# Row tiles reloaded whole, a slot list turned one tile sooner, and finer waits ahead of a down product

## The chip, the core and the metric

The kernel runs on one core of one Trainium2 chip. The core has a matrix engine (TensorE, PE in the profile, with its weight loads shown as PEld), a vector engine (VectorE, DVE), a scalar engine (ScalarE, ACT), GpSimd (POOL) and a sync engine that issues DMAs (SyncE, SP). Each engine works through its own instruction list in order and waits on semaphores. The metric is the device time of one execution in microseconds; the runs before have a median of 1178.56 us.

## The reference, cut to what matters

2048 tokens of width 512 pass two gated blocks. The first picks one of four feed-forward experts by token id. The second is a mixture of 64 experts with top 6 of 64, group limited, capacity 192, plus one shared expert.

```python
x = x + tanh(g_xattn) * xattn(layernorm(x), token_ids, ctx)
h = layernorm(x)                                  # 2048 x 512
scores = softmax(h @ gate_weight.T)               # 2048 x 64, the "logits"
topk_w, topk_i = top_k(scores kept to the 3 best of 8 groups, 6)
slot = topk_i * 192 + min(rank within the expert, 191)
buf[slot] = h[token]
out = (silu(buf @ Wg) * (buf @ Wu)) @ Wd          # per expert, 192 slots
y = sum(out[slot] * topk_w)
shared = silu(h @ Sg.T) * (h @ Su.T) @ Sd.T       # inner width 704
x = x + tanh(g_ffn) * (y + shared)
```

## The kernel before, in words

The program is written out by hand, engine by engine; there is no scheduler. It has three stages.

**Stage A**, to about 155 us, is the first block, one tile of 128 tokens after another. Its results x1 and h (the normalised rows) are scattered by GpSimd to a DRAM tensor `x1_rows` of 2048 rows, x1 in the first 512 columns and h in the second 512. When the last scatter has landed, SP loads h back into the SBUF tile `rows` as 16 token tiles of 128 partitions by 512 columns: the first four tiles by L374, the other twelve by L376 in three loads of four tiles (1 MB each). Behind these two loads of `xrow` (1 MB each, L383) stand on the same queue.

**Routing front, 155 to 197 us.** PE turns h so that the 512 channels lie on partitions: `turnB(c)`, c = 0..3, does four token tiles in 16 transposes (L1403), for each channel block k of 128 its four tiles, into PSUM bank k. ACT copies each bank to `hTf` (L635). `logit(c)` multiplies the four blocks with the gate weights (L1411; the trace counts each of its four matmuls twice). DVE copies the result to `lgT` (L1006), `turn_logits(c)` turns it back (L1419) and DVE keeps it (L1009). `turn_group(0, 0)` turns two tiles of `xrow` for the shared expert (L1431). A run of 40 matmuls on the identity (`keep_warm`, L1314) stands ahead of all that.

**Stage B, 197 to 404 us,** is the shared expert, in eight groups of 256 tokens, one `stepB(g)` each. PE does six gate and up products `gate_up(m)` (L1305 to L1307), ACT and DVE make from each the activation tile `actB[m]`, a high part (L661) and a low part (L1185, which counts up `s_blo`), PE turns the next group, and `down` multiplies with the down weights: 15 matmuls (five K-tiles of 128 by three) for each of two token tiles (L1453), then 4 for the last K-tile of 64 (L1459). In the first three groups DVE does the routing arithmetic in the gaps between its own steps: the lists `gaps[0..2]`. In group 1 PE does `count()` (L1478) after its third gate product, on the prefix sums `pre` of DVE. The slot numbers come in group 2, and GpSimd then scatters token ids to `slot_token` in 96 indirect DMAs (L536). When all have landed SP loads `slot_list` (L424). In the last group PE turns it (L1515) ahead of the sixth gate product, DVE copies it (L1144) and makes the row indices `gtok` (L1151), and GpSimd gathers the rows of experts 0 and 1 into `xg` (L548). PE turns expert 0's rows (`turn_x`, L1508) between the two token tiles of the last `down`.

**Stage C, 404 to about 1140 us,** runs the 64 experts (L1565, L1567, L1582). PE goes from one expert to the next, with weights loaded, and split by ACT and DVE, ahead.

Of the kernel before, what the change touches and what calls it, by code (L numbers as in the profile page):

```python
# [28 lines left out]
P = 128  # L29
# [9 lines left out]
T, H = 2048, 512  # L39
KH = H // P  # L40
# [34 lines left out]
def build(nc, x, tid, ctxT, g_x, g_f, gateT, wgu, wdA, wdB, sgu, sdA, sdB, out):  # L75
# [6 lines left out]
    with ctx:  # L82
        def sem(name):
            return ctx.enter_context(nc.semaphore(name))
# [20 lines left out]
        ident = keep("ident", [P, P], F32)  # L105
# [24 lines left out]
        rows = sb("rows", [P, NTOK, RW], F32, at=xs_at)[0]  # L130
# [118 lines left out]
        PS = ctx.enter_context(nc.psum_tensor("PS", [P, 8, H], F32))  # L249
# [23 lines left out]
        s_bn1, s_ag1, s_bn2, s_ag2 = sem("stats1"), sem("aggregate1"), sem("stats2"), sem("aggregate2")  # L273

        s_shhi, s_shlo = sem("shared_hi_ready"), sem("shared_lo_ready")
        s_h0 = [sem(f"h_first_loaded{k}") for k in range(KH)]
        s_hl = [None] + [sem(f"h_loaded{i}") for i in range(1, 4)]
        s_tB, s_hTf = sem("hB_turned"), sem("hTf_ready")
        s_lg, s_lgT, s_lgb, s_lgc = sem("logitsT_done"), sem("logitsT_kept"), sem("logits_turned"), sem("logits_kept")
# [66 lines left out]
        def _(sp):  # L346
# [23 lines left out]

            sp.wait_ge(s_x1s[0], 16 * ((NT + 1) // 2))
            sp.wait_ge(s_x1s[1], 16 * (NT // 2))
            for k in range(KH):
                sp.dma_start(rows[:, 0:4, k * P:(k + 1) * P], x1_tiled[:, 0:4, H + k * P:H + (k + 1) * P]).then_inc(s_h0[k], 16)  # L374
            for c in range(1, 4):
                sp.dma_start(rows[:, 4 * c:4 * c + 4, 0:H], x1_tiled[:, 4 * c:4 * c + 4, H:2 * H]).then_inc(s_hl[c], 16)  # L376

# [403 lines left out]
        def _(dve):  # L781
# [388 lines left out]
            def stepB(g, gp, more, routing=()):  # L1170
                for m in range(6):
                    n = 6 * g + m
                    if m < MSW:
                        dve.wait_ge(s_suB, n + 1)
                        if not isinstance(g, int) or n > 1:
                            dve.wait_ge(s_bhi, n - 1)
                        v.tensor_tensor(acB[:, m % 2, :], PS[:, 2 + m % 2, GN:2 * GN], suB[:, m % 2, :], ALU.mult).then_inc(s_acB, 1)  # L1177
                    else:
                        dve.wait_ge(s_suR, g + 1)
                        dve.wait_ge(s_bhi, n - 1)  # L1180
                        v.tensor_tensor(acB[MSR:P, m % 2, :], PS[MSR:P, 2 + m % 2, 0:GN], suB[MSR:P, m % 2, :], ALU.mult)
                        dve.wait_ge(s_suB, n + 1)
                        v.tensor_tensor(acB[0:MSR, m % 2, :], PS[MSR:P, 2 + m % 2, 0:GN], suB[0:MSR, m % 2, :], ALU.mult).then_inc(s_acB, 1)
                    dve.wait_ge(s_bhi, n + 1)
                    v.tensor_tensor(actB[:, 1, m, :], acB[:, m % 2, :], actB[:, 0, m, :].bitcast(F32),  # L1185
                                    ALU.subtract).then_inc(s_blo, 1)
                    if m < len(routing):
                        routing[m]()
                    if not more and m == 4:
                        slot_lists()  # L1190
                if more:
                    loB(g + 1, 1 - gp)
                    for step in routing[6:10]:
                        step()
                    residB(g, gp)
                    for step in routing[10:]:
                        step()
# [101 lines left out]
        def _(pe):  # L1299
# [91 lines left out]
            pe.wait_ge(s_h2lo, NT)  # L1391
            pe.wait_ge(s_ac, NT)

            def turnB(c):
                if c > 0:
                    pe.wait_ge(s_hl[c], 16)
                for k in range(KH):
                    if c == 0:
                        pe.wait_ge(s_h0[k], 16)
                    if c > 0:  # L1400
                        pe.wait_ge(s_hTf, KH * (c - 1) + k + 1)
                    for n in range(4):
                        last = nc.tensor.transpose(PS[:, k, n * P:(n + 1) * P], rows[:, 4 * c + n, k * P:(k + 1) * P], ident[:, :])  # L1403
                    last.then_inc(s_tB, 1)
# [17 lines left out]
            def turn_group(g, gp):  # L1422
                for q in range(GROUP):
                    if q == 0:
                        pe.wait_ge(s_xr[gp], (g - gp) * 8 + 16)
                    if isinstance(g, int) and g == 0:
                        pe.wait_ge(s_hTf, 4 * KH)
                    else:
                        pe.wait_ge(s_glo, GROUP * g + q - 1)
                    for k in range(KH):  # L1430
                        last = nc.tensor.transpose(PS[:, q, k * P:(k + 1) * P], xrow[:, gp, q, H + k * P:H + (k + 1) * P], ident[:, :])  # L1431
                    last.then_inc(s_tg2, 1)
# [16 lines left out]
            def down(g, gp, between=None):  # L1449
                def whole(q, m):  # L1450
                    lo = SGU + m * H
                    for pa, pb in ((0, 0), (0, 1), (1, 0)):
                        mm(PS[:, 4 + q, :], actB[:, pa, m, q * P:(q + 1) * P], sh_part(pb, lo, H),  # L1453
                           start=(m == 0 and pa == pb), stop=False)

                def rest(q):

                    for pa in range(2):
                        last = mm(PS[:, 4 + q, :], actB[:, pa, MSW, q * P:(q + 1) * P], sh_part(0, SGU + MSW * H, H),  # L1459
                                  start=False, stop=(pa == 1))  # L1460
                    return last
                pe.wait_ge(s_blo, 6 * g + 5)
                if not isinstance(g, int) or g > 0:
                    pe.wait_ge(s_res, GROUP * g)
                for q in range(GROUP):
                    for m in range(MSW):
                        whole(q, m)
                    if q == 0 and between is not None:
                        between()
                pe.wait_ge(s_blo, 6 * g + 6)  # L1470
                for q in range(GROUP):
                    rest(q).then_inc(s_dn, 1)
# [37 lines left out]

            def stepB(g, gp, more):
                for m in range(6):
                    if not more and m == 5:
                        pe.wait_ge(s_lc, 16)
                        nc.tensor.transpose(PS[0:HC, 0, 0:2 * E], slot_list[:, :], ident[:, :]).then_inc(s_lct, 1)  # L1515
                    gate_up(g, gp, m)
                    if isinstance(g, int) and g == 1 and m == 2:
                        count()
                    if isinstance(g, int) and g == 1 and m == 3:
                        ranks()  # L1520
                if more:
                    turn_group(g + 1, 1 - gp)
                    down(g, gp)
                else:
                    down(g, gp, lambda: turn_x(0, 0))
            turnB(0)
            for c in range(4):
                if c < 3:
                    turnB(c + 1)
                else:  # L1530
                    turn_group(0, 0)
                logit(c)
                if c > 0:
                    turn_logits(c - 1)
            turn_logits(3)
            pe.wait_ge(s_shlo, len(SH_CHUNKS))
            pe.wait_ge(s_glo, GROUP)
# [121 lines left out]
```

## Time and profile before

| | us |
|---|---|
| median of 3 runs (1177.23 to 1180.9) | 1178.56 |
| the profiled execution, time | 1179.44 |
| the profiled execution, span of its trace | 1177.7 |
| PE busy | 1121.8 |
| DVE busy | 870.9 |
| ACT busy | 738.6 |
| POOL busy | 496.0 |

Busy times say little here, since the engines have different limits in each stage. What the change is worth is read where PE stands idle: at what it waits, and what it does next. The clock column of a view by stretch is the clock granted to TensorE, 1.00 being 2.4 GHz and 0.50 being 1.2 GHz.

### The profile page before, as it was taken

To read this page: it belongs to the slowest core of one execution; us is meant where nothing else is said; L and a number is where in the kernel's file an instruction comes from. 1 tells how busy PE (TensorE), PEld (TensorE's weight loads), DVE (VectorE), ACT (ScalarE), POOL (GpSimd) and SP (SyncE) were. 2 spreads that over 40 slices of the span, in tenths; PEclk is the share of its full clock that TensorE was granted. 3 is DMA by queue.
4 is the path that set the end of the run, shared out by engine and by line. 5 is a ranking of instruction groups with operands and counts; after the bars stand their busy time and mean duration, and the time that the engine had idled before them with its cause. 6 is when DMAs were issued, how large, how long until landed. Compare 5 with 4: busy or idle time off the path is not lost.

```text
span 1177.7 us, 25355 instructions
## 1 busy us (share of the span) xinstructions
PE 1121.8 (95%) x7109; PEld 985.0 (84%) x7110; DVE 870.9 (74%) x1945; ACT 738.6 (63%) x1507; POOL 496.0 (42%) x457
## 2 busy tenths in 40 slices
PE   3999979999999899999999999999999999999992
PEld 3788865899999888888898888888898988888881
DVE  7787753774333588888888888888888888888861
ACT  3222243223222488888888888888888888888861
POOL 4445310017777234444343534444443534444423
PEclk8999989999999999999999999999999999999996
DMA  4553251114444388887888888888888888888838
GB/s 176 149 187 126 97 185 53 55 55 135 135 144 129 120 263 268 254 265 250 254 265 248 267 247 269 253 264 259 256 260 252 269 245 275 251 269 257 259 50 143
DMA packets 70558, 240.14 MB, mean 204 GB/s; under 512 B 13407, under 2 KB 15583, under 8 KB 61630
## 3 DMA queue, kind: packets, MB, share of 16 engines
q1 hardware_dynamic: 38494, 169.73, 43.1%
q0 software_dynamic: 32032, 70.01, 23.9%
q8 instruction: 17, 0.28, 0.1%
q14 instruction: 15, 0.12, 0.0%
HBM read 193.39 MB, written 48.46 MB: 205 GB/s over the span
## 4 chain that ended last, share of the span: by engine, by line
PE 89%; DVE 4%; DMA 2%; POOL 1%; issue 1%; ACT 1%; SPq 0%; POOLq 0%; DVEq 0%; ACTq 0%
PE PS L1565 25%; PE PS L1582 23%; PE PS L1567 12%; PE PS L1305 6%; PE PS L1307 6%; PE PS L1306 6%; PE PS L1453 4%; PE PS L1508 4%; PE PS L1411 1%; DMA rows<-x_rows 1%; PE PS L1335 1%; PE PS L1362 1%; PE PS L1403 1%; POOL out L581 1%; PE PS L1459 1%
## 5 line engine op out<-in xcount | busy, mean ns | idle before, releaser
L1565 PE MATMUL PS<-xT,parts 128*128 128x384 f32 (+1 forms) x1536 | 433.4, 353 | 0.0
L1567 PE MATMUL PS<-xT,parts 128*128 128x192 f32 (+1 forms) x1536 | 386.7, 252 | 0.0
L563 POOL DMA_INDIRECT out<-ot,tokc x128 | 186.2, 1455 | 382.6 <-ACT ot L748 348.9
L1211 DVE TENSOR_TENSOR parts<-raw,parts 128x704 fp32r<-128x704 f32 (+2 forms) x448 | 336.9, 797 | 2.1 <-ACT parts L687 0.3
L687 ACT ACTIVATE parts<-raw 128x704 fp32r<-128x704 f32 (+2 forms) x448 | 299.7, 710 | 4.6 <-PE PS L1459 4.6
L1565 PEld LDWEIGHTS PS<-xT,parts 128*128 128x128 f32 (+1 forms) x1536 | 275.1, 179 | 11.3
L1582 PE MATMUL PS<-parts,actC 128*96 128x512 f32 (+1 forms) x1152 | 280.9, 397 | 0.0
L1567 PEld LDWEIGHTS PS<-xT,parts 128*128 128x128 f32 (+1 forms) x1536 | 278.5, 181 | 2.8
L1582 PEld LDWEIGHTS PS<-parts,actC 128*96 128x96 f32 (+1 forms) x1152 | 181.2, 162 | 72.0 <-DVE actC L1253 0.7
L548 POOL DMA_INDIRECT xg<-token_rows,gtok x128 | 135.3, 1057 | 60.2 <-issue 38.4
L536 POOL DMA_INDIRECT slot_token<-tok_id,slot_of x96 | 94.1, 981 | 127.1 <-DVE slot_of L1125 98.1
L1242 DVE TENSOR_TENSOR guC<-PS,xlC 128x384 f32<-128x384 f32 (+1 forms) x192 | 106.3, 553 | 55.8 <-ACT xlC L709 55.8
L709 ACT ACTIVATE xlC<-PS 128x384 f32<-128x384 f32 (+1 forms) x192 | 93.5, 487 | 67.9 <-PE PS L1567 67.8
L1249 DVE TENSOR_TENSOR acC<-guC,suC 128x192 f32<-128x192 f32 (+1 forms) x192 | 70.5, 367 | 55.3 <-ACT suC L715 55.3
L1305 PE MATMUL PS<-hTg,parts 128*128 128x256 f32 x352 | 100.3, 285 | 0.4 <-DVE acB L1177 0.4
L1306 PE MATMUL PS<-hTg,parts 128*128 128x256 f32 x352 | 99.6, 283 | 0.0
L1307 PE MATMUL PS<-hTg,parts 128*128 128x256 f32 x352 | 99.6, 283 | 0.0
L721 ACT ACTIVATE actC<-acC 128x192 fp32r<-128x192 f32 (+1 forms) x192 | 69.2, 360 | 46.4 <-DVE acC L1249 46.3
L748 ACT ACTIVATE ot<-PS,wcol 96x512 f32<-96x512 f32 x128 | 79.5, 671 | 1.6 <-PE PS L1582 1.6
L654 ACT ACTIVATE suB<-PS 128x256 f32<-128x256 f32 x40 | 15.3, 383 | 96.3 <-PE PS L1307 96.3
L715 ACT ACTIVATE suC<-guC 128x192 f32<-128x192 f32 (+1 forms) x192 | 69.9, 364 | 7.7 <-DVE guC L1242 2.5
L1216 DVE TENSOR_TENSOR xT<-PS,xT 128x384 fp32r<-128x384 f32 x128 | 70.0, 547 | 2.7 <-ACT xT L698 2.7
(213 smaller groups left out, 1473.5 us busy)
## 6 DMA issues: line engine op xcount, KB each, us to landing
raw<-wgu SPq DMA_DIRECT2D x64, 1408.0 KB
raw<-wdA SPq DMA_DIRECT2D x64, 512.0 KB, 6.6
raw<-wdB SPq DMA_DIRECT2D x64, 192.0 KB, 7.8
xrow<-x_rows SPq DMA_DIRECT2D x8, 1024.0 KB, 6.4
token_rows<-rows SPq DMA_DIRECT2D x4, 1152.0 KB, 12.5
raw<-ctxT SPq DMA_DIRECT2D x4, 1024.0 KB, 10.0
out<-xrow SPq DMA_DIRECT2D x8, 512.0 KB, 2.9
out<-fb POOLq DMA_DIRECT2D x8, 512.0 KB, 12.4
```

Source lines behind the costliest of these rows:

```text
L536: pool.indirect_dma_start(slot_token, bass.IndirectOffsetOnAxis(ap=slot_of[:, i, k:k + 1], axis=0), tok_id[:, i:i + 1], None, bounds_check ...
L548: pool.indirect_dma_start(xg[:, par, c, :], None, token_rows, bass.IndirectOffsetOnAxis(ap=gtok[:, par, c:c + 1], axis=0), bounds_check=T ...
L563: pool.indirect_dma_start(out, bass.IndirectOffsetOnAxis(ap=tokc[:, par, c:c + 1], axis=0), ot[:, par, c, :], None, bounds_check=T - 1, oo ...
L687: nc.scalar.activation(w_part(par, 0, lo, n, r), raw[0:r, par * WE + lo:par * WE + lo + n], ACT.Copy).then_inc(s_whi, 1)
L1211: v.tensor_tensor(w_part(par, 1, lo, n, r), raw[0:r, par * WE + lo:par * WE + lo + n], w_part(par, 0, lo, n, r).bitcast(F32), ALU.subtract ...
L1242: v.tensor_tensor(guC[0:MT[m], m, :, :], PS[0:MT[m], cbank(par, m), 0:CAP], xlC[0:MT[m], m, :, :], ALU.add).then_inc(s_cg, 1)
L1305: mm(dst, ah, bh, start=(n == 0), stop=False)
L1306: mm(dst, ah, bl, start=False, stop=False)
L1307: last = mm(dst, al, bh, start=False, stop=(n == len(terms) - 1))
L1565: mm(PS[0:r, b0 + u, 0:2 * CAP], w_part(par, 0, lo, r), xT[:, par, k, :, :].rearrange("p t n -> p (t n)"), start=(k == 0), stop=False)
L1567: last = mm(PS[0:r, b0 + u, 0:CAP], w_part(par, 1, lo, r), xT[:, par, k, 0, :], start=False, stop=(k == KH - 1))
L1582: last = mm(PS[0:HC, 4 + c, :], actC[0:r, par, pa, m, c * HC:(c + 1) * HC], w_part(par, pb, WGU + m * H, H, r), start=(m == 0 and pa == pb ...
```

## The change

The change has three parts. The first: the first four tiles of `rows` are loaded as four whole tiles [128 x 512], in pieces of 2048 bytes, instead of four channel blocks of all four tiles [128 x 4 x 128], in pieces of 512 bytes; `turnB_first` transposes tile by tile as they land, and raises `s_tB` for all four banks with the last tile; and `logit(0)` now stands ahead of `turnB(1)`. The second: in the last group the slot list is turned on PE ahead of the fifth gate product instead of the sixth, and copied on DVE after the fourth step instead of the fifth. The third: `down` waits for each activation tile ahead of the first matmul that reads it, instead of for five tiles ahead of all.

```diff
-        s_h0 = [sem(f"h_first_loaded{k}") for k in range(KH)]
+        s_h0 = [sem(f"h_tile_loaded{n}") for n in range(4)]
@@ SP
-            for k in range(KH):
-                sp.dma_start(rows[:, 0:4, k * P:(k + 1) * P], x1_tiled[:, 0:4, H + k * P:H + (k + 1) * P]).then_inc(s_h0[k], 16)
+            for n in range(4):
+                sp.dma_start(rows[:, n, 0:H], x1_tiled[:, n, H:2 * H]).then_inc(s_h0[n], 16)
@@ DVE, stepB
-                    if not more and m == 4:
+                    if not more and m == 3:
                         slot_lists()
@@ PE
+            def turnB_first():
+                for n in range(4):
+                    pe.wait_ge(s_h0[n], 16)
+                    for k in range(KH):
+                        last = nc.tensor.transpose(PS[:, k, n * P:(n + 1) * P], rows[:, n, k * P:(k + 1) * P], ident[:, :])
+                        if n == 3:
+                            last.then_inc(s_tB, 1)
+
             def turnB(c):
-                if c > 0:
-                    pe.wait_ge(s_hl[c], 16)
+                pe.wait_ge(s_hl[c], 16)
                 for k in range(KH):
-                    if c == 0:
-                        pe.wait_ge(s_h0[k], 16)
-                    if c > 0:
-                        pe.wait_ge(s_hTf, KH * (c - 1) + k + 1)
+                    pe.wait_ge(s_hTf, KH * (c - 1) + k + 1)
@@ PE, down
-                pe.wait_ge(s_blo, 6 * g + 5)
                 if not isinstance(g, int) or g > 0:
                     pe.wait_ge(s_res, GROUP * g)
                 for q in range(GROUP):
                     for m in range(MSW):
+                        if q == 0:
+                            pe.wait_ge(s_blo, 6 * g + m + 1)
                         whole(q, m)
@@ PE, stepB
-                    if not more and m == 5:
+                    if not more and m == 4:
                         pe.wait_ge(s_lc, 16)
@@ PE, routing front
-            turnB(0)
-            for c in range(4):
-                if c < 3:
-                    turnB(c + 1)
-                else:
-                    turn_group(0, 0)
-                logit(c)
-                if c > 0:
-                    turn_logits(c - 1)
+            turnB_first()
+            logit(0)
+            turnB(1)
+            turnB(2)
+            logit(1)
+            turn_logits(0)
+            turnB(3)
+            logit(2)
+            turn_logits(1)
+            turn_group(0, 0)
+            logit(3)
+            turn_logits(2)
             turn_logits(3)
```

On PE the routing front stood so before, from the last identity matmuls to the last turned logits (`rows` are the loaded tiles, `hTf` the turned ones, `lgT` the logits):

```order
L1314 MATMUL PS<-ident 128x128 x40
L1403 MATMUL PS<-ident,rows 128x128 x32
L1411 MATMUL PS<-hTf,gate_w 64x512 x4
L1403 MATMUL PS<-ident,rows 128x128 x16
L1411 MATMUL PS<-hTf,gate_w 64x512 x4
L1419 MATMUL PS<-ident,lgT 128x64 x4
L1403 MATMUL PS<-ident,rows 128x128 x16
L1411 MATMUL PS<-hTf,gate_w 64x512 x4
L1419 MATMUL PS<-ident,lgT 128x64 x4
L1431 MATMUL PS<-ident,xrow 128x128 x8
L1411 MATMUL PS<-hTf,gate_w 64x512 x4
L1419 MATMUL PS<-ident,lgT 128x64 x8
```

And so it stands now, in the same place:

```order
L1314 MATMUL PS<-ident 128x128 x40
L1398 MATMUL PS<-ident,rows 128x128 x16
L1415 MATMUL PS<-hTf,gate_w 64x512 x4
L1407 MATMUL PS<-ident,rows 128x128 x32
L1415 MATMUL PS<-hTf,gate_w 64x512 x4
L1423 MATMUL PS<-ident,lgT 128x64 x4
L1407 MATMUL PS<-ident,rows 128x128 x16
L1415 MATMUL PS<-hTf,gate_w 64x512 x4
L1423 MATMUL PS<-ident,lgT 128x64 x4
L1435 MATMUL PS<-ident,xrow 128x128 x8
L1415 MATMUL PS<-hTf,gate_w 64x512 x4
L1423 MATMUL PS<-ident,lgT 128x64 x8
```

The first logits have moved ahead of the second 16 transposes; the count of every kind is the same.

On DVE, in the last group of the shared expert, the copy of the slot list and the two row indices move past one product and its low part:

```order
 L1177 TENSOR_TENSOR acB<-PS,suB 128x256
 L1185 TENSOR_TENSOR actB<-acB,actB 128x256
-L1177 TENSOR_TENSOR acB<-PS,suB 128x256
-L1185 TENSOR_TENSOR actB<-acB,actB 128x256
 L1144 COPY list_T<-PS 96x128
 L1151 TENSOR_SCALAR gtok<-list_T 96x2 x2
+L1177 TENSOR_TENSOR acB<-PS,suB 128x256
+L1185 TENSOR_TENSOR actB<-acB,actB 128x256
 L1181 TENSOR_TENSOR acB<-PS,suB 64x256
 L1183 TENSOR_TENSOR acB<-PS,suB 64x256
```

The list is taken after the fourth activation tile, no longer after the fifth.

On PE, the last group's `down` with its waits, before:

```order
L1453 MATMUL PS<-parts,actB 128x512 [waits shared_added,actB_lo]
L1453 MATMUL PS<-parts,actB 128x512 x14
L1508 MATMUL PS<-ident,xg 128x96 [waits slot_list_ready,hTg_lo,expert_rows_loaded0]
L1508 MATMUL PS<-ident,xg 128x96 x7
L1453 MATMUL PS<-parts,actB 128x512 x15
```

and now:

```order
L1457 MATMUL PS<-parts,actB 128x512 [waits actB_lo,shared_added]
L1457 MATMUL PS<-parts,actB 128x512 x2
L1457 MATMUL PS<-parts,actB 128x512 [waits actB_lo]
L1457 MATMUL PS<-parts,actB 128x512 x2
L1457 MATMUL PS<-parts,actB 128x512 [waits actB_lo]
L1457 MATMUL PS<-parts,actB 128x512 x2
L1457 MATMUL PS<-parts,actB 128x512 [waits actB_lo]
L1457 MATMUL PS<-parts,actB 128x512 x2
L1457 MATMUL PS<-parts,actB 128x512 [waits actB_lo]
L1457 MATMUL PS<-parts,actB 128x512 x2
L1513 MATMUL PS<-ident,xg 128x96 [waits slot_list_ready,hTg_lo,expert_rows_loaded0]
```

One wait for five tiles has become five waits, each carried by a matmul; no matmul moved.

## Rows read from the trace of the kernel before

**Rows 1.** Waits of PE over the whole span: us in total, times, longest.

```profile
PE PS L1403 <- DMA rows<-x_rows: 5.8, 5, 3.0
PE PS L1508 <- DMA xg<-token_rows,gtok: 2.9, 1, 2.9
PE PS L1453 <- DVE actB L1185: 1.7, 2, 1.4
```

**Rows 2.** Groups of instructions by line, 418 to 1100 us: busy, mean ns, idle before.

```profile
L1565 PE MATMUL PS<-xT,parts 128*128 128x384 f32 (+1 forms) x1422 | 401.3, 353 | 0.0
```

**Rows 3.** Chain that ended last, 160 to 198 us: start, us, what.

```profile
163.23 0.51 SPq L374
...
163.78 8.85 DMA rows<-x_rows
...
172.67 3.42 PE PS L1403 x16
...
179.67 1.90 PE PS L1403 x16
...
192.42 3.59 PE PS L1411 x8
```

**Rows 4.** Timeline, 164 to 170 us: start, us, engine, line, what.

```profile
164.70 0.63 PE L1403 MATMUL PS<-ident,rows 128*128 128x128 f32 x4 [0.77 <-DMA rows<-x_rows]
...
168.69 0.99 PE L1403 MATMUL PS<-ident,rows 128*128 128x128 f32 x4 [0.89 <-DMA rows<-x_rows]
169.72 0.60 ACT L635 ACTIVATE hTf<-PS 128x512 f32<-128x512 f32 x1 [1.28 <-PE PS L1403]
```

**Rows 5.** Stretches of 1 us: busy of each engine, then PEclk, DMA share, GB/s.

```profile
166.00:167.00 1.00, 0.24 (x3) 0.00 (x1) 1.00 (x3) 0.88 (x2) 0.00 (x0) 1.00 0.76 218
...
169.00:170.00 1.00, 0.68 (x4) 0.28 (x2) 0.00 (x0) 0.28 (x1) 0.00 (x0) 0.50 1.05 389
...
397.00:398.00 1.00, 0.67 (x5) 0.68 (x6) 0.00 (x0) 0.00 (x0) 0.81 (x1) 0.78 0.62 161
```

**Rows 6.** Loads of `rows` by their lines, L374 first, then L376.

```profile
DMA to landing us min/median/max: 2.9/3.9/5.4
...
DMA to landing us min/median/max: 8.8/11.0/13.2
```

**Rows 7.** Timeline, 216 to 233 us, groups 0 and 1 of stage B.

```profile
216.21 7.12 PE L1453 MATMUL PS<-parts,actB 128*128 128x512 f32 x30 [1.36 <-DVE actB L1185]
...
228.53 0.42 DVE L1177 TENSOR_TENSOR acB<-PS,suB 128x256 f32<-128x256 f32 x1
...
232.99 0.10 PEld L1478 LDWEIGHTS PS<-pre,ones 128*128 128x128 bf16 x1 [0.33 <-DVE sm L1078]
```

**Rows 8.** Chain that ended last, 383 to 405 us, the last group.

```profile
390.28 0.42 DVE actB L1185
...
393.31 3.97 DMA xg<-token_rows,gtok
397.33 1.36 PE PS L1508 x8
...
404.16 0.18 PE PS L1565
```

**Rows 9.** Timeline: the `down` of group 1 on PE, and DVE's fourth step of group 7.

```profile
241.96 7.07 PE L1453 MATMUL PS<-parts,actB 128*128 128x512 f32 x30
...
387.40 0.42 DVE L1185 TENSOR_TENSOR actB<-acB,actB 128x256 fp32r<-128x256 f32 x1 [0.48 <-ACT actB L661]
```

**Rows 10.** Timeline: first scatter, list load, its turning; last row: DMA view, us to landing.

```profile
258.67 0.99 POOL L536 DMA_INDIRECT slot_token<-tok_id,slot_of  x1 [98.09 <-DVE slot_of L1125]
...
382.94 0.33 SPq L424 DMA_DIRECT2D slot_list<-slot_token  x1
...
388.75 0.27 PE L1515 MATMUL PS<-ident,slot_list 128*96 128x128 f32 x1
...
slot_list<-slot_token SPq DMA_DIRECT2D x1, 48.0 KB, 1.7
```

## The prediction

> **What bounds the kernel now.** I read the waits of PE first, since PE is busy for 95% of the span: what PE stands idle for is what a change of order can give back. Three of its waits touch the changed lines: 5.8 us on the reloaded rows, 2.9 us on the gathered rows of expert 0, and 1.7 us in two waits on low parts of the activations, one of 1.4 and so one of 0.3 [rows 1]. Next the expert stage: from 418 to 1100 us its matmuls show no idle time ahead of them [rows 2]. PE alone sets its pace, so a start that comes earlier moves the end by as much, and I cost only what happens before 404 us.
>
> Then the chain that ended last, in the routing front. The reader is to see two things: it runs through SP's issues and the DMA of `rows` until 172.67, and from there to 196.01 (192.42 and 3.59) through PE without a break [rows 3]. The timeline shows the first four loads releasing PE one after another, from 164.70 to 168.69 [rows 4]. In the last group the chain leaves PE: it goes through DVE's low part of the fifth tile at 390.28, the row indices, the gather from 393.31 and only at 397.33 comes back to PE [rows 8].
>
> **The first part, routing front.** Before, PE waits for the second four tiles (172.67) before it does any logits, though the first four were there at 168.69. From 172.67 to 196.01 it does three blocks of 16 transposes, four logits, two turned logits and one turned group. Now `turnB_first` ends with the fourth tile, and what follows it up to the end of `logit(3)` is the same list: four logits, three blocks of transposes, two turned logits, the turned group. So the work has a price without any model: 196.01 - 172.67 = 23.34 us. In it the first block of 16 took 3.42 us and the next of the same kind 1.90 [rows 3]; the granted clock was at 0.50, its 1.2 GHz level, from about 169 on, after PE had stood mostly idle [rows 5]. Without that the list is 23.34 - 1.52 = 21.82 us.
>
> When does it start? Two steps. First, the fourth tile. It cannot land before its issue at 163.23 and the shortest landing of these loads, 2.9 us [rows 3, 6]: 166.1. At the latest it lands as now, 168.69. Between: in 512-byte pieces the engines moved 218 GB/s in the stretch at 166, in 2048-byte pieces 389 at 169 [rows 5]. The first quarter lands by about 164.7 [rows 4], and three more of 262 KB at 389 GB/s take 2.0: 166.7. I take 166.6. Second, from the last burst of transposes to the first logits: ACT must copy a bank, and now no bank is complete before the last tile. Before, ACT started 1.03 us after the burst at 168.69 and took 0.60 [rows 4]; that makes 1.63, at half the clock, and I take 1.6. Logits start at 168.2, the list ends at 190.0, against 196.01: **6.0 us less**. Bounds from the two landings: 6.5 and 3.9.
>
> Who could be late next? The second four tiles: PE asks for them when `logit(0)` ends, 168.2 + 3.6 = 171.8, and they land now at 163.78 + 8.8 = 172.6 [rows 3, 6]; they stand on the queue behind the first four, so they should come the same 2.1 us earlier, at 170.5. The third load lands 2.7 us after the second (11.0 against 8.8 from an issue half a microsecond later [rows 3, 6]), at 173.2, and PE reaches it at 171.8 + 1.9 = 173.7; ACT's copies of the block between, at 0.6 each, keep up with 1.90 for a block. The second logits hold nothing up. If the second load came at 172.6 as before, PE would wait 0.8. The logits feed DVE, which feeds stage B, so that stage moves as a whole, scatters included: their first one waits 98 us for DVE's slot numbers [rows 10].
>
> The clock is the open point of this part. PE is still thinly used from 164 to 168.2, for 4 us in place of 8.7. I take no fall; a fall costs what it cost before, 1.5 us.
>
> **The third part, waits tile by tile.** In group 0 PE waits 1.36 us until 216.21 [rows 7]. With the finer waits `down` can start then; the fifth tile, ready at 216.2, is asked for after twelve matmuls of 0.236 (7.07 over 30 [rows 9]), 2.8 us later. So that wait goes. Is it a gain? What is late next is DVE: in groups 0 and 1 it does the routing besides its own steps, at 228.53 it begins a product without having been idle [rows 7], and `count()` needs the last prefix sum. There, at 232.99, the weight load of PE had already waited 0.33 us for DVE [rows 7]. A PE that comes 1.36 us sooner to the third gate product waits there for that product or at `count()` 1.36 us longer. DVE's list from 216 to 233 does not depend on `down`: nothing of it waits for PE there. I take **0** for this wait; bounds 0 and 1.36. The four extra waits a group ride on matmuls, as the rows of the change show, and the fifth tile's is met in the other groups, where there was no wait before: 0.
>
> **The second part, the last group.** The gather hangs on DVE's low part, at 390.28 for the fifth tile; the same step for the fourth tile is at 387.40 [rows 8, 9]. The list is now copied behind that one, so indices and gather come 2.88 us sooner and the rows land at 397.33 - 2.88 = 394.45. The list must be turned by then: it would be on PE at 388.75 - 2.88 = 385.87, and it lands at 382.94 + 1.7 = 384.64 [rows 10], 1.2 us to spare, both ends moving alike. Behind that wait on PE would stand two gate products and `down`, behind DVE's the fifth product. PE comes to `turn_x` at 397.33 - 2.9 = 394.4, and 0.3 sooner without the small wait on the fifth tile: 394.1, so 0.3 of idle time is left. Gain 2.9.
>
> The second gain is the clock. After the idle stretch it was falling at 397 to 398 (0.78 [rows 5]), and from `turn_x` to the experts PE took 404.16 - 397.33 = 6.83 us [rows 8]. At the full clock 19 matmuls of 0.236 are 4.5 and the eight small transposes 0.7 (half of 1.36, an estimate): 5.2. Gain 1.6, if 0.3 us of idle time leaves the clock up, which I take. The splitting of expert 0's rows on ACT and DVE lies beside those 15 matmuls. **4.5 us less** in all; bounds 2.0 (clock falls, gather 0.9 late for other traffic) and 4.9 (no idle time).
>
> **Sum.** 6.0 + 0 + 4.5 = 10.5 us. The profiled execution took 1179.44 (span 1177.7), 0.9 above the median shown; 1179.44 - 10.5 = **1168.9**, 0.8% under the median. About 0.3%, 3.5 us, is what a measurement of this kernel can tell from no change.
>
> **A rule against it.** The Trainium skill, page "DMA: Bandwidth & Descriptors", section "Specifications", gives 512 bytes as the smallest transfer at line rate. By it whole rows would gain nothing over the pieces. This trace does not agree: 218 against 389 GB/s [rows 5].
>
> **The rivals.**
> - The loads land no sooner. For it: the rate of 218 may come from engines that had run out of work, not from short pieces. Then the fourth tile comes at 168.69, the first part gives 3.9, the time is 1171.0. Chance 0.12. The skill's rule above leads here.
> - The clock falls in the front all the same. For it: it fell before, with PE thinly used since 164; against it, that lasts half as long now. 6.0 becomes 4.5: 1170.4. Chance 0.20.
> - The finer waits do pay in group 0. For it: the 1.36 is there [rows 7]. Against it: PE's wait at 232.99. 1167.5. Chance 0.05.
> - The change doesn't do what it says: the scatters do not move with PE, and PE waits for the list. At 385.87 - 6.0 = 379.9 it would wait 4.8 us for 384.64; with a fall of the clock, 1.5, the gain is 10.5 - 6.3 = 4.2: 1175.2, the edge of no change. Against it: the scatters start on DVE's slot numbers. Chance 0.07.
> - Slower. `logit(0)` and all behind it now need the last of the four tiles whole. If the engines share their time among all queued loads instead of serving them in order, it lands with the last of 6.3 MB: 163.2 + 6.3 MB / 389 GB/s = 179.4. Then logits start at 181.0, at a low clock, and end at 181.0 + 23.3 = 204.3, 8.3 late; with 4.5 back, 1183.2. It is slower than before once the tile lands after 175.6. Against it: the 1 MB loads land one after another, 8.8, 11.0, 13.2 [rows 6]. Chance 0.03.
>
> **Numbers.** My forecast has 0.53, for 1168.9, with a range of its own from 1167.1 to 1170. The range for all reaches down to 1166.5 (1179.44 - 6.5 - 4.9 = 1168.0, 0.9 less for a run at the median, and half of the wait in group 0) and up to 1173.0 (loads no sooner, and 2 us of clock or gather). It leaves out the last two rivals. Faster by over 0.3%: 0.53 + 0.12 + 0.20 + 0.05 and a little less for the unforeseen, 0.88; the edge case and small mishaps 0.08; slower 0.04.
>
> **What will show it.** The chain has the first logits at about 168 and the last ending near 190. The wait ahead of `down` in group 0 is gone and one of about its size stands at the third gate product or at `count()`. `turn_x` comes with under 0.5 us of idle time, and the experts start near 393.7. Wrong would be: the fourth tile after 168, a granted clock of 0.50 between 168 and 176, a wait at the turned slot list, or idle time ahead of the experts' matmuls.

## The result, and the profile after

The changed kernel takes **1171.88 us** (median of 5, 1170.63 to 1173.72) beside 1178.56 us for the kernel before (median of 5, 1177.23 to 1182.15). The ratio is 0.9938, with a 95% interval from 0.9917 to 0.9959: 0.6% faster, 6.7 us. The profiled execution has a span of 1170.2 us, 7.5 less than before. The forecast was 1168.9, 10.5 us under the profiled execution before (1179.44). The time lies inside the prediction's wider range (1166.5 to 1173.0) but outside the forecast's own (1167.1 to 1170), and about two thirds of the forecast gain came.

The waits of PE after (us in total, times, longest), with the lines that answer to [rows 1]:

```profile
PE PS L1398 <- DMA rows<-x_rows: 2.7, 3, 1.4
PE PS L1305 <- DVE acB L1177: 1.1, 2, 0.7
...
PE PS L1483 <- DVE sm L1078: 0.8, 1, 0.8
PE PS L1415 <- ACT hTf L635: 0.7, 1, 0.7
...
PE PS L1513 <- DMA xg<-token_rows,gtok: 0.2, 1, 0.2
```

The wait on the gathered rows fell from 2.9 to 0.2, that on the reloaded rows from 5.8 to 2.7, and the one on DVE's low parts is gone. In its place the wait on DVE at L1305 has grown, from 0.4 in one piece to 1.1 in two, and one at L1483 is new; so is a short one on ACT's copy (L1415), which the order made.

The chain that ended last in the routing front (start, us, what), beside [rows 3]:

```profile
163.03 5.49 DMA rows<-x_rows
...
168.56 0.67 PE PS L1398 x4
...
169.95 5.34 PE PS L1415 x8
175.29 3.64 PE PS L1407 x32
178.94 3.58 PE PS L1415 x8
...
189.79 3.59 PE PS L1415 x8
...
193.40 0.69 DVE lgT L1006
```

From 169.95 on PE does its list without a break, as forecast: when it asks for the second and third loads they have landed. But the list begins 1.7 us later than forecast, and its first entry, the first logits, takes 5.34 us, where the later ones take 3.58. The last logits end at 193.38 (189.79 and 3.59), 2.63 us before the 196.01 of [rows 3].

Stretches of 1 us there (busy of PE, PEld, DVE, ACT and POOL, then PEclk, DMA share and GB/s), beside [rows 5]:

```profile
164.00:165.00 1.00, 0.00 (x0) 0.00 (x0) 1.00 (x3) 0.00 (x0) 0.00 (x0) 1.00 0.68 219
165.00:166.00 1.00, 0.66 (x5) 0.47 (x5) 1.00 (x2) 0.00 (x0) 0.00 (x0) 1.00 0.79 209
166.00:167.00 1.00, 0.61 (x4) 0.37 (x4) 1.00 (x3) 0.00 (x0) 0.00 (x0) 1.00 0.87 219
...
169.00:170.00 1.00, 0.27 (x3) 0.05 (x1) 0.00 (x0) 0.70 (x2) 0.00 (x0) 1.00 1.07 410
170.00:171.00 1.00, 1.00 (x2) 0.37 (x3) 0.00 (x0) 1.00 (x3) 0.00 (x0) 0.54 1.04 389
...
173.00:174.00 1.00, 1.00 (x3) 0.37 (x2) 0.00 (x0) 0.00 (x0) 0.00 (x0) 0.75 1.04 387
```

The same columns before, for the two stretches ahead of the one at 166 in [rows 5]:

```profile
164.00:165.00 1.00, 0.30 (x3) 0.33 (x4) 1.00 (x3) 0.00 (x0) 0.00 (x0) 1.00 1.13 314
165.00:166.00 1.00, 0.74 (x7) 0.50 (x5) 1.00 (x2) 0.26 (x1) 0.00 (x0) 1.00 1.09 277
```

Two things are to be seen. With 2048-byte pieces the loads move 209 to 219 GB/s from 164 to 167, no more than the 314, 277 and 218 of the 512-byte pieces in the same stretches. And the clock is at its 1.2 GHz level from shortly after 170 into the 173 stretch: PE was busy for 0.66 and 0.61 of the stretches at 165 and 166 and for 0.27 of that at 169, and then the first logits ran through the low clock.

The timeline of PE at the `down` of group 0 and behind it (start, us, what, idle before), beside [rows 7]:

```profile
211.96 7.07 PE L1457 MATMUL PS<-parts,actB 128*128 128x512 f32 x30
...
226.37 0.39 PE L1305 MATMUL PS<-hTg,parts 128*128 128x256 f32 x1 [0.69 <-DVE acB L1177]
...
230.35 0.20 PE L1483 MATMUL PS<-pre,ones 128*128 128x64 bf16 x1 [0.84 <-DVE sm L1078]
```

No idle time stands ahead of `down`; 0.69 and 0.84 stand where PE meets DVE next.

The chain in the last group, beside [rows 8]:

```profile
384.73 0.43 DVE actB L1185
385.16 0.21 DVE list_T L1144
...
387.77 3.65 DMA xg<-token_rows,gtok
391.46 0.88 PE PS L1513 x8
392.34 3.45 PE PS L1457 x15
395.79 0.91 PE PS L1463 x4
396.70 0.18 PE PS L1573
```

From `turn_x` to the experts PE takes 396.70 - 391.46 = 5.24 us, in place of 6.83. The experts begin 404.16 - 396.70 = 7.46 us sooner than before: 2.63 of it from the front and 4.8 from here. That is the whole difference of the spans (7.5), so in these two executions nothing was won or lost behind 397 us.

### The profile page after: what moved, and what is told of

It is laid out like the page before. It is cut to its first block, busy times and chain, and to the rows that moved or that the text cites. A ratio compares the mean times of both kernels' runs of the same rounds, so it can differ in the third digit from the quotient of the medians.

```text
span 1170.2 us, 25356 instructions
## 1 busy us (share of the span) xinstructions
PE 1120.3 (96%) x7108; PEld 983.5 (84%) x7110; DVE 871.1 (74%) x1945; ACT 738.0 (63%) x1507; POOL 496.5 (42%) x457
## 4 chain that ended last, share of the span: by engine, by line
PE 90%; DVE 4%; DMA 1%; POOL 1%; issue 1%; ACT 1%; SPq 0%; POOLq 0%; DVEq 0%
PE PS L1573 25%; PE PS L1590 23%; PE PS L1575 12%; PE PS L1305 6%; PE PS L1307 6%; PE PS L1306 6%; PE PS L1457 4%; PE PS L1513 4%; PE PS L1415 1%; PE PS L1335 1%; PE PS L1362 1%; PE PS L1314 1%; POOL out L581 1%; PE PS L1463 1%; PE PS L1435 1%
## 5 line engine op out<-in xcount | busy, mean ns | idle before, releaser
L1305 PE MATMUL PS<-hTg,parts 128*128 128x256 f32 x352 | 100.3, 285 | 1.1 <-DVE acB L1177 1.1
```

Source lines behind the costliest of these rows:

```text
L1305: mm(dst, ah, bh, start=(n == 0), stop=False)
```

## Experiments

The question was the front: why did the first four tiles not land sooner, and why did the clock fall? The theories for the landing: the loads queued right behind the first four delay them (Q); DVE's work on the shared weights disturbs them (D); or rows that have just been written are slow to read (F). Beside these, the order of the work and the shape of the loads, channel blocks against whole tiles, were taken apart. The front's length is taken from the first issue of L374 to DVE's copy of the last logits, since the issue itself varies by a microsecond; before it was 196.03 - 161.71 = 34.3, after 193.40 - 161.70 = 31.7.

| kernel | first issue | fourth load used by PE | from issue | first logits, us | front | time |
|---|---|---|---|---|---|---|
| before | 161.71 | 168.69 | 7.0 | 3.58 (16 transposes at the low clock) | 34.3 | 1178.56 |
| after | 161.70 | 168.56 | 6.9 | 5.34 | 31.7 | 1171.88 |
| after, again | 161.38 | 168.86 | 7.5 | 6.18 | 33.3 | 1172.32 |
| hold_back | 161.85 | under 166.95 | under 5.1 | 3.65 | 29.9 | 1169.99 (one run) |
| dve_later | 162.62 | 169.76 | 7.1 | 5.34 | 32.0 | 1173.16 (one run) |
| from_input | 161.63 | 168.40 | 6.8 | 5.20 | 31.5 | 1171.34 (one run) |
| blocks_ahead | 161.86 | 168.71 | 6.9 | 3.58 | 29.2 | 1169.78 (one run) |
| blocks_timed (the same) | 161.46 | 168.78 | 7.3 | 4.91 | 31.3 | 1170.81 |
| blocks_hold2 | 161.32 | 167.88 | 6.6 | 3.65 | 30.1 | 1170.53 |
| tiles_old_order | 161.60 | 168.42 | 6.8 | 4.34 | 33.9 | 1174.92 (one run) |
| list_late | 161.48 | 168.35 | 6.9 | 5.16 | 31.5 | 1177.79 |
| one_wait | 162.52 | 168.42 | 5.9 | 3.65 | 29.0 | 1171.86 |
| kept_warm | 162.49 | not seen, PE was later | | 3.58 | 33.3 | 1174.45 |
| kept_warm2 | 161.67 | 169.06 | 7.4 | 3.58 | 30.9 | 1171.31 |

Landings, logits and fronts are of one profiled execution each. The times come from several chips, so each is to be held against the kernel before on its own: 1180.41 for hold_back, dve_later, from_input and blocks_ahead; 1179.46 for list_late, one_wait, kept_warm and blocks_hold2; 1179.75 for the rest behind the first two rows.

**hold_back: the loads behind are issued only when the first four have landed.**

```diff
             for n in range(4):
                 sp.dma_start(rows[:, n, 0:H], x1_tiled[:, n, H:2 * H]).then_inc(s_h0[n], 16)
+            for n in range(4):
+                sp.wait_ge(s_h0[n], 16)
             for c in range(1, 4):
```

> The changed kernel, with the three 1 MB loads of the later tiles and the xrow loads issued only after the first four tiles have landed. Open: why the fourth tile came at 168.56 and not at 166.6. Theory Q (the engines share their time with the loads queued behind, or with their issue): alone, the four tiles move at about 390 GB/s and the fourth lands by 166.7, 1.9 us sooner. Theories D (DVE's work on the shared weights slows the loads) and F (rows scattered just before are slow to read): it lands at 168.0 to 168.6 as now. Either way the later tiles come about 2 to 4 us later than now, and the front ends 0 to 3 us later; the time is of no interest.

Stretches of 1 us of this kernel (columns as above):

```profile
164.00:165.00 1.00, 0.11 (x2) 0.07 (x2) 1.00 (x3) 0.00 (x0) 0.00 (x0) 1.00 0.94 303
165.00:166.00 1.00, 0.91 (x7) 0.68 (x8) 1.00 (x3) 0.00 (x0) 0.00 (x0) 1.00 0.95 322
```

And its timeline of PE:

```profile
164.96 2.68 PE L1400 MATMUL PS<-ident,rows 128*128 128x128 f32 x16 [0.89 <-DMA rows<-x_rows]
168.37 3.65 PE L1417 MATMUL PS<-hTf,gate_w 128*64 128x512 f32 x8 [0.73 <-ACT hTf L637]
172.56 1.97 PE L1409 MATMUL PS<-ident,rows 128*128 128x128 f32 x16 [0.53 <-DMA rows<-x_rows]
175.27 0.98 PE L1409 MATMUL PS<-ident,rows 128*128 128x128 f32 x7 [0.74 <-DMA rows<-x_rows]
```

With nothing behind them the same four loads move 303 to 322 GB/s at 164 to 166, in place of 219 and 209, and all have landed by 166.95, where the chain of waits has SP go on. PE turns the 16 blocks in one run of 2.68 us, the clock stays at 1.00, and the first logits begin at 168.37, close to the 168.2 of the forecast. The loads behind then come later, which costs PE 0.53 and 0.74 us of waits. Landing against landing, the four loads took 5.1 us from the first issue in place of 6.8 (168.52 - 161.70). This is one execution, but with others queued behind them the four loads took 5.9 to 7.5 us in every other row of the table that shows them. So theory Q is borne out, though not with the numbers expected: alone the loads moved 303 to 322 GB/s and not 390, and the fourth tile came by 166.95 and not by 166.7.

**dve_later: DVE stands still while the first four tiles land.** Ahead of the fourth chunk of the shared weights' low parts DVE waits for all four tiles.

```diff
             for n_, (lo, n, r) in enumerate(SH_CHUNKS[:-1]):
                 dve.wait_ge(s_shhi, n_ + 1)
+                if n_ == 3:
+                    for t_ in range(4):
+                        dve.wait_ge(s_h0[t_], 16)
```

> The changed kernel, with DVE's last seven low parts of the shared weights held back until the first four tiles have landed, so that DVE is idle from about 162 on. Theory D (DVE busy slows the loads into SBUF): the rate between 164 and 168 rises from 215 to 390 GB/s and the fourth tile lands by 166.7. Theories Q and F: the rate stays near 215 GB/s and the tile lands at 168.0 to 168.6. DVE's low parts then end about 5 us later, near 174 to 177, and the first logits are copied a little later, which costs the front nothing or under 1 us.

DVE is idle from 164 to 169, and the rate is on the whole no better: 229, 293, 248, 158 and 195 GB/s in the five stretches from 164, with the fourth tile 7.1 us after the first issue. Theory D falls.

**from_input: the first four tiles come from a tensor written long before.**

```diff
             for n in range(4):
-                sp.dma_start(rows[:, n, 0:H], x1_tiled[:, n, H:2 * H]).then_inc(s_h0[n], 16)
+                sp.dma_start(rows[:, n, 0:H], x.rearrange("(i p) h -> p i h", p=P)[:, n, :]).then_inc(s_h0[n], 16)
```

> The changed kernel, with the first four tiles loaded from the input x instead of from the rows scattered just before; it leaves out the true rows of the first 512 tokens, so their routing differs. Theory F (freshly scattered rows are slow to read): the fourth tile lands by 166.7. Theories Q and D: at 168.0 to 168.6. The rest of the kernel should take the same to within 1 us.

The fourth tile lands 6.8 us after the first issue, as after; theory F falls as the cause of the late landing. The rate in the stretches at 166 and 167 is 350 and 373 GB/s here, and still the fourth tile is not there before 168.40. Bytes of the loads behind were among those that moved: from 162.5 to 168.5 the DMA queues moved 1.81 MB here, 1.40 MB in the changed kernel and 1.08 MB in hold_back, and the four tiles are 1.05 MB. Why this kernel moved more in the same time is open.

**blocks_ahead and blocks_timed: the loads of before, with the new order.** Channel blocks of 512-byte pieces, transposed block by block, and `logit(0)` ahead of `turnB(1)`.

```diff
-            for n in range(4):
-                sp.dma_start(rows[:, n, 0:H], x1_tiled[:, n, H:2 * H]).then_inc(s_h0[n], 16)
+            for k in range(KH):
+                sp.dma_start(rows[:, 0:4, k * P:(k + 1) * P], x1_tiled[:, 0:4, H + k * P:H + (k + 1) * P]).then_inc(s_h0[k], 16)
...
-                for n in range(4):
-                    pe.wait_ge(s_h0[n], 16)
-                    for k in range(KH):
+                for k in range(KH):
+                    pe.wait_ge(s_h0[k], 16)
+                    for n in range(4):
                         last = nc.tensor.transpose(PS[:, k, n * P:(n + 1) * P], rows[:, n, k * P:(k + 1) * P], ident[:, :])
-                        if n == 3:
-                            last.then_inc(s_tB, 1)
+                    last.then_inc(s_tB, 1)
```

> The changed kernel with the load part undone: the first four tiles again come as four channel blocks, and the transposes go block by block, but the logits stay ahead of the second transposes. If the gain of the front comes from the order alone, nothing is lost: the fourth block lands near 168.6 as before, three of the four copies of ACT are made by then, the first logits start near 169.3 in place of 169.95 and end at 172.9 at the full clock or about 174.7 with a fall of it, against 175.29. The front then ends 0.5 to 2.3 us sooner than in the changed kernel. If whole tiles were worth something, it ends later.

The chain of blocks_ahead:

```profile
168.71 0.66 PE PS L1398 x4
169.36 3.58 PE PS L1414 x8
```

The fourth block comes 6.9 us after the first issue, like the fourth tile. The logits follow the burst directly, since ACT has copied the first three banks by then: 0.65 us behind the burst's start in place of the 1.39 that whole tiles need. The clock did not fall in this execution, and the front is 29.2 us; it ends at 191.03, 2.35 us sooner than in the changed kernel. The same kernel was then timed, with the changed kernel again beside it:

> The changed kernel with the first four tiles loaded and turned as channel blocks, as before, timed. If whole tiles are worth nothing and the order of the logits gave the front's gain: from the first issue to the end of the last logits about 29.2 us, and the time 0 to 2.5 us below the changed kernel's on the same chip, more where the changed kernel's clock falls. Rival (whole tiles give part of the gain): above it.

> The changed kernel unaltered, timed beside the next three on one chip: ratio to the kernel before 0.993 to 0.995. Its granted clock may or may not fall behind the first transposes; if it stays up, the front is about 1.7 us shorter than in the first trace.

blocks_timed took 1170.81 us (1170.12 to 1173.24), with a ratio to the kernel before of 0.9928 (95% interval [0.9915, 0.9942]); the changed kernel again 1172.32 (1171.37 to 1173.86), 0.9933 [0.9919, 0.9946]. The blocks are 1.5 us lower, but the intervals lie over each other. In the profiled execution of blocks_timed the clock did fall (first logits 4.91 us), and in the one of the changed kernel it fell for longer (6.18). So the low clock comes and goes with the same code, and it moves the first logits by up to 2.6 us (6.18 less 3.58).

**tiles_old_order: whole tiles, with the order of before.**

```diff
             turnB_first()
-            logit(0)
             turnB(1)
+            logit(0)
             turnB(2)
```

> The changed kernel with the second four tiles' transposes back ahead of the first logits, the loads left as whole tiles. If the order gives the front's gain: PE waits for the second four tiles until about 172, has a low clock behind that, and from the first issue to the end of the last logits it takes 33.5 to 34.5 us as in the kernel before (34.3), about 2.5 us more than in the changed kernel's trace. Rival (the loads as whole tiles give it): about 32.

Its chain:

```profile
171.16 3.68 PE PS L1407 x16
174.84 4.34 PE PS L1415 x8
```

PE waits 2.1 us for the second four tiles, then works at the low clock. The front is 33.9 us, 0.4 under that of before; whole tiles give next to nothing without the order, and blocks_ahead shows the order giving all of it without whole tiles. The one run is 4.8 us under the kernel before on its chip, as much as the last group gave in the profile.

**blocks_hold2: blocks, with the last eight tiles and `xrow` held back until the first four are there.** The second four stay queued.

```diff
             for c in range(1, 4):
+                if c == 2:
+                    for n in range(4):
+                        sp.wait_ge(s_h0[n], 16)
```

> The changed kernel with the first four tiles loaded and turned block by block as before, and with the loads of the last eight tiles and of xrow issued only after those have landed; the load of the second four tiles stays close behind. Theory Q (loads queued behind take engine time from the first ones): the fourth block lands at 167.0 to 167.8, the logits run from 167.7 to 171.5 at the full clock, the second four tiles are there by then, and the front ends 190.0 to 190.5, 3 us sooner than in the changed kernel and 0.6 to 1 sooner than with blocks alone. Against it: the later loads come late and PE waits for the third four tiles, which it reaches at about 173.3.

1170.53 us (1169.02 to 1172.1), ratio 0.9925 [0.9913, 0.9938]. The fourth block came 6.6 us after the first issue with 1 MB queued behind it, so holding back the rest brought little, and the block was used at 167.88, just behind the 167.0 to 167.8 expected; blocks with nothing behind them were not tried. The first logits ran at the full clock from 168.47 and the second four were there. But a wait of 1.00 us for the third four stood ahead of 175.01: that case against it came. The front is 30.1 us, and it ends at 191.42, not at 190.0 to 190.5.

**kept_warm and kept_warm2: matmuls on the identity between the tiles.** 12 more ahead of the front and 4, 4, 4, 10 behind the four tiles; in kept_warm2 half as many.

```diff
-            keep_warm(7, 40)
+            keep_warm(7, 52)
...
+                    keep_warm(7, 4 if n < 3 else 10)
```

> The changed kernel with more identity matmuls: 12 more ahead of the first tile, 4 behind each of the first three tiles and 10 behind the fourth, while ACT copies. It tells what the fall of the clock cost. Theory: the fourth tile lands at 168.6 as now, the granted clock stays at 1.00, the first logits take 3.6 us in place of 5.3, and the time is 1.3 to 1.8 us below the changed kernel's. Rival (the first logits are slow for another cause): they still take 5.3 us and the time is the same or a little above.

The chain of kept_warm:

```profile
167.39 0.44 PE PS L1398 x4
167.83 0.89 PE PS L1314 x8
...
174.05 3.58 PE PS L1416 x8
```

That missed: four of these matmuls stand in the trace as eight passes of 0.11 us each, twice what was counted on (the 40 of before stand as 80 as well), and PE became the late one. The first logits run at the full clock, but only from 174.05. 1174.45 us (1173.79 to 1175.53), ratio 0.9957 [0.9945, 0.997].

> The changed kernel with half as many additional identity matmuls as in the first try, where each counted for two passes of PE and they held PE up by 4 us: 6 ahead of the first tile, 2 behind each of the next three tiles, 5 behind the fourth. Theory (the clock's fall cost 1.7 us): no fall, the first logits take 3.6 us and start no later than 170, and the time is 0 to 1.7 us below the changed kernel's on the same chip, the more the oftener that one's clock falls. Rival (the matmuls cost what they save): the same time.

With half as many PE is late by little: the first logits take 3.58, as expected, but begin at 170.83 and not by 170, and the front is 30.9 us although the fourth tile came only at 169.06. 1171.31 us (1169.87 to 1171.53), ratio 0.9924 [0.991, 0.9938]. Its times lie in 1.7 us, those of the changed kernel beside it in 2.5; its interval overlaps with that of the changed kernel.

**list_late: the second part undone.** The slot list is turned ahead of the sixth product and copied behind the fifth step, as before.

```diff
-                    if not more and m == 3:
+                    if not more and m == 4:
                         slot_lists()
...
-                    if not more and m == 4:
+                    if not more and m == 5:
                         pe.wait_ge(s_lc, 16)
```

> The changed kernel with the second part undone: the slot list turned and copied one tile later. My theory: the gather starts 2.9 us later, PE waits 2.9 to 3.1 us ahead of the turned rows, the granted clock may fall to 0.50 behind that, and the time is 2.8 to 4.8 us above the changed kernel's (2.8 if the clock stays up). Rival (the gather was hidden, and the front gave all of the gain): under 1 us above it.

Its chain in the last group:

```profile
387.62 0.21 DVE list_T L1144
...
390.22 3.99 DMA xg<-token_rows,gtok
...
394.26 1.19 PE PS L1513 x8
395.45 4.76 PE PS L1457 x15
...
401.12 0.18 PE PS L1573
```

The wait is back with 3.5 us, and behind it the clock is down: 4.76 us for the 15 matmuls that take 3.45 after. The experts begin at 401.12, 4.4 us later than after; counted from DVE's copy of the last logits (192.99 here, 193.40 after) it is 4.8, what the part gave after. 1177.79 us (1176.29 to 1178.54), ratio 0.9984 [0.9976, 0.9993]; against 0.9938 that is 0.0046, 5.4 us, somewhat above the 2.8 to 4.8 that was expected. The gather took 3.99 here and 3.65 after, which is where the wait got longer than 3.1.

**one_wait: the third part undone.**

```diff
+                pe.wait_ge(s_blo, 6 * g + 5)
                 if not isinstance(g, int) or g > 0:
                     pe.wait_ge(s_res, GROUP * g)
                 for q in range(GROUP):
                     for m in range(MSW):
-                        if q == 0:
-                            pe.wait_ge(s_blo, 6 * g + m + 1)
                         whole(q, m)
```

> The changed kernel with the third part undone: one wait for five tiles ahead of each down product. My theory (DVE sets the pace in groups 0 and 1, so PE's wait only moves): 1.4 us of wait come back ahead of down in group 0, the 0.7 at the third gate product and the 0.8 at count() go, and the last group loses the 0.3 us it had; the time is 0 to 0.4 us above the changed kernel's, not to be told apart. Rival (the finer waits paid their 1.4 us): 1.4 to 1.7 us above it.

Its timeline of PE:

```profile
211.72 2.55 PE L1457 MATMUL PS<-parts,actB 128*128 128x512 f32 x10 [1.36 <-DVE actB L1185]
...
228.51 0.20 PE L1482 MATMUL PS<-pre,ones 128*128 128x64 bf16 x1 [0.17 <-DVE sm L1078]
```

The wait of 1.36 us is back, and the one at `count()` shrinks from 0.84 to 0.17. From DVE's copy of the last logits to `count()` PE takes 228.51 - 191.56 = 36.95 us here and 230.35 - 193.40 = 36.95 after: DVE sets that time, with the finer waits or without. The removed 1.36 is the 0.69 and what `count()` waits more (0.84 less 0.17). Up to the experts, which begin at 395.20 here, it is 203.64 against 203.30 us, so the part is worth about 0.3 there, in the last group. 1171.86 us (1170.01 to 1175.18), ratio 0.9941 [0.9927, 0.9955]: no difference from the changed kernel that the times can show.

## Why the prediction was right or wrong

**Front: 6.0 forecast, 2.6 came.** That is under the lower of the two bounds as well (3.9), since two rivals came at once, the late landing and the fall of the clock, each priced alone; two of the signs named for being wrong, a fourth tile after 168 and a clock of 0.50 between 168 and 176, came with them. That the total still lies in the range is owed to the width of that range and to the second part, not to the front.

Right was the mechanism: work whose tiles are there goes ahead of the wait. Right too were the price of the list at the full clock (193.38 - 169.95 - 1.76 = 21.67 us against 21.82) and the step from the burst over ACT's copy to the logits (1.4 us against 1.6). Two terms were mis-sized, the landing by 2.0 us and the clock by 1.8, and with the tenths that came back (0.2 in ACT's step, 0.2 in the rest of the list) they are the whole miss of 3.4. That the second and third loads would be there was in part luck: they landed at about 172.0 and 174.7 (8.5 and 10.7 us behind issues at 163.50 and about 164.0), not at 170.5 and 173.2. PE asked for the second only at 175.29 and for the third behind it; with these landings, a list begun at 168.2 would have waited for them, for about 1 us by an estimate from these figures.

The step that failed is the landing: "in 512-byte pieces the engines moved 218 GB/s in the stretch at 166, in 2048-byte pieces 389 at 169", and from it 166.6 for the fourth tile. It landed at 168.52 and PE used it at 168.56, 2.0 us later. The 218 was the lowest of the stretches: in the same trace the same pieces moved 314 and 277 GB/s at 164 and 165. So the rate was not the pieces' doing: whole tiles move 209 to 219 with loads queued behind them, and 303 to 322 when nothing is queued there (hold_back). Nor could 389, taken where only 1 MB loads were under way, be had: even alone the four tiles took 5.1 us from the first issue, where 166.6 allows 4.9. The rival "the loads land no sooner" had the landing right, with a chance of 0.12; its reason, engines that had run out of work, is not excluded.

The prediction set aside a rule of the Trainium skill, page "DMA: Bandwidth & Descriptors", section "Specifications", by which 512 bytes are enough for line rate. These rows agree with it as far as they go (blocks used 6.6 to 7.3 us after the first issue, whole tiles 5.9 to 7.5), and the prediction was wrong to set it aside on one stretch. The same page of the Trainium skill, section "Queues, rings and completion order", has each engine consume a queue's descriptors in ring order, with no barrier between their writes. If the first half were all, the loads behind would cost the first four nothing; hold_back shows a cost of 1.7 us (6.8 less 5.1).

What stays open is how they do. The 1.40 and 1.81 MB moved up to 168.5 show that loads behind were served before the fourth tile was in. But in the changed kernel the DMA share was 0.68 to 0.87 in the stretches from 164 to 168, so engines also stood idle. No run separates the two, nor SP's issues from the transfers. The last rival of the prediction, engines that share their time among all queued loads, is near to what came, but it was priced only at its extreme, a landing at 179.4.

The other term is the clock: "I take no fall; a fall costs what it cost before, 1.5 us." It fell, and cost 5.34 - 3.58 = 1.76; that rival had a chance of 0.20. Whether it falls is not settled by the code alone: four profiled executions with the same front (after, after again, list_late, one_wait) have first logits of 5.34, 6.18, 5.16 and 3.65 us. It did not fall in hold_back, where the 16 transposes run in one piece, nor in blocks_ahead and blocks_hold2, nor in the two kernels with identity matmuls between the tiles. Each of these was profiled once, and blocks_timed, which is blocks_ahead again, met a fall; so none of them is shown to prevent it.

**Third part: 0 forecast, 0 came.** The wait of 1.36 went from `down` to the third product of group 1 and to `count()`, as forecast, and one_wait shows no change of the time that can be told from noise with the part undone.

**Second part: 4.5 forecast, 4.8 came.** The gather started 2.9 us sooner against the front, as forecast, and took 3.65 us in place of 3.97, which is the 0.3 above the forecast and was not foreseen. 0.2 us of idle time was left where 0.3 was forecast, the granted clock was 1.00 in every stretch from 386 to 404, and 5.24 us from `turn_x` to the experts stand against a forecast of 5.2. The list landed at 382.1 and was turned at 383.21, 1.1 us to spare against 1.2. GpSimd's scatters began 2.7 us sooner (256.0 for 258.67), with the front, so the rival in which they do not move with PE fell.

No version was shown to be faster than the changed kernel. blocks_timed, blocks_hold2 and kept_warm2 have ratios of 0.9924 to 0.9928 against its 0.9933 and 0.9938, with intervals that overlap.

## What to carry to other kernels

When an engine waits for a second load while the first has landed, first try putting the work whose operands are there ahead of the wait: here that order was worth the front's whole gain, and the shape of the loads nothing that could be measured. Don't take a transfer rate from one stretch in which other loads are queued on the same queue: read the stretches beside it, and a stretch in which the loads run alone. If the first ones are urgent, the later ones can be held back, but price the waits that this makes behind them: in hold_back and blocks_hold2 the landing came sooner, and no gain of time over the changed kernel was shown. Before a removed wait is booked as a gain, follow the engine that it waited for to the next place where the two meet.

## What had not been expected of the hardware

- With loads issued later on the same queue the four ahead of them were slower: 6.8 us from the first issue to the landing of the fourth in place of 5.1, 209 to 219 GB/s in place of 303 to 322 (one execution without them, hold_back).
- The same instructions in the front met a low clock in some profiled executions and none in others: first logits of 3.65 to 6.18 us. Why is open.
- A matmul of 128 columns on the identity appears as two passes of 0.11 us (x8 for four), a transpose of the same size as one.
